# Sparse mixture of a graph network: results scattered to their nodes' places, weight copies on the vector engine

**Profiler page.** The page is one execution under the profiler, slowest core; times in us unless marked ns, Lnnn a source line. Parts: engine busy times, 40 slices in busy tenths (PEclk is TensorE's granted clock), DMA queues, the critical chain, the costliest instruction groups (busy, mean ns, idle before and its releaser), DMA issues.

```text
span 2529.6 us, 33484 instructions
## 1 busy us (share of the span) xinstructions
PE 2048.4 (81%) x10777; PEld 1569.8 (62%) x10777; DVE 1455.7 (58%) x3206; ACT 1146.9 (45%) x2655; POOL 975.2 (39%) x868
## 2 busy tenths in 40 slices
PE   3431266988988978999999997999899899989880
PEld 2421265887888866444444564688688688777760
DVE  8988656887987984777777366222212221364113
ACT  4300242444444443777777443465366456431330
POOL 2002767777777677777100005100000000027556
PEclk9655678999999986999999998999999999979995
DMA  8950052122122142677767143143244234302334
GB/s 316 339 161 1 9 182 60 25 81 64 30 76 64 36 130 79 171 188 196 193 186 185 47 124 90 55 116 108 69 125 119 76 95 128 107 28 75 116 104 117
DMA packets 296210, 282.59 MB, mean 112 GB/s; under 512 B 137552, under 2 KB 272851, under 8 KB 295311
## 3 DMA queue, kind: packets, MB, share of 16 engines
q1 hardware_dynamic: 263093, 266.16, 35.8%
q0 software_dynamic: 31744, 10.55, 2.2%
q10 hardware_dynamic: 1242, 4.25, 0.6%
HBM read 188.27 MB, written 101.43 MB: 115 GB/s over the span
## 4 chain that ended last, share of the span: by engine, by line
PE 54%; DVE 4%; POOL 3%; issue 2%; ACT 2%; DMA 2%; POOLq 0%; ACTq 0%; SPq 0%; DVEq 0%
PE bank L1315 18%; PE bank L1179 7%; PE bank L1172 7%; PE bank L1301 3%; PE bank L1342 3%; PE bank L1227 2%; PE bank L1478 2%; PE bank L1233 2%; POOL xs_d L944 2%; PE bank L1110 2%; PE bank L1488 2%; PE bank L1229 1%; POOL yg L964 1%; PE bank L1273 1%; DVE am L2331 1%
## 5 line engine op out<-in xcount | busy, mean ns | idle before, releaser
L879 POOL DMA_INDIRECT cells<-val,idx x672 | 742.6, 1105 | 441.4 <-DVEq L2240 202.4
L2331 DVE SCALAR_TENSOR_TENSOR am<-row,below_s,RA 128x500 fp32r<-128x500 f32 (+1 forms) x700 | 436.2, 676 | 52.6 <-PE bank L1110 52.1
L1110 PE MATMUL bank<-V,am 128*125 128x260 f32 x2500 | 387.1, 295 | 71.1 <-DVE am L2331 70.1
L1812 ACT ACTIVATE turn<-piece 128x458 fp32r<-128x458 f16 x525 | 306.8, 587 | 217.9 <-PE bank L1315 193.5
L1315 PE MATMUL bank<-turn,Z_hi 125*128 125x458 f32 x1050 | 397.5, 379 | 5.7 <-issue 5.7
L1110 PEld LDWEIGHTS bank<-V,am 128*125 128x125 f32 x2500 | 331.3, 189 | 106.9 <-DVE am L2331 101.2
L1315 PE MATMUL bank<-turn,Z_lo 125*128 125x458 f32 x1050 | 392.5, 374 | 0.0
L1724 ACT ACTIVATE side<-row,plus_s 128x500 f16<-128x500 f32 (+1 forms) x448 | 257.9, 656 | 5.8 <-DVE am L2528 5.7
L927 POOL TENSOR_TENSOR XT_lo<-xT_s,XT_hi 128x250 fp32r<-128x250 f32 x5 | 3.6, 721 | 628.8 <-ACT xT_s L1842 628.8
L2696 DVE TENSOR_TENSOR scaled<-bank,RD 128x458 f32<-128x458 f32 x42 | 24.7, 630 | 353.2 <-PE bank L1315 353.2
L1097 PE MATMUL bank<-V,a 128*125 128x260 f32 x1250 | 198.3, 293 | 31.4 <-ACT a L1627 27.6
(11 more groups left out here) (505 smaller groups left out, 2871.9 us busy)
## 6 DMA issues: line engine op xcount, KB each, us to landing
piece<-cells_t SPq DMA_DIRECT2D x105, 572.5 KB, 3.8
cells<-VR SPq DMA_DIRECT2D x25, 896.0 KB, 16.8
cells<-zeros SPq DMA_DIRECT2D x25, 896.0 KB, 30.8
cells_t<-strip SPq DMA_DIRECT2D x50, 400.0 KB, 4.8
RA<-cells SPq DMA_DIRECT2D x30, 625.0 KB
ring<-cells SPq DMA_DIRECT2D x30, 625.0 KB
cells<-val,idx POOLq DMA_INDIRECT x672
y_d<-ystage SPq DMA_DIRECT2D x38, 224.0 KB
```

The lines of the kernel that those rows point to most:

```text
L879: pool.indirect_dma_start(out=cells, out_offset=bass.IndirectOffsetOnAxis(ap=at, axis=0), in_=number, in_offset=None).then_inc(done, 16)
L1110: last = mm(bank[4 + d][0:P, 0:260], am[:, k % NY, d * P:(d + 1) * P], V[:, s, m % HEADS, :], start=i == 0, stop=i == T - 1)
L1812: fn(turn32[:, t % KQ, :], piece[t // KQ][:, t % KQ, :], ACT.Copy).then_inc(t32_rdy, 1)
L2331: stt(am[:, y % NY, 0:n], row1[:, m % 3, 0:n], below_s[:, s, h:h + 1], slot_of(c, s)[:, 0:n], ALU.is_ge, ALU.mult).then_inc(am_rdy, 1)
```

**Timings so far.**

| what | value |
|---|---|
| time, median of 3 runs | 2537.44 us (2534.03 to 2540.6) |
| the profiled execution's own time | 2531.35 us |
| its span | 2529.6 us |
| busy: PE, DVE, ACT, POOL | 81%, 58%, 45%, 39% |
| stretch 2349 to 2380: PE busy, POOL busy, DMA share | 29.33 of 31 us, 16.38 us, 0.40 |
| stretch 2380 to 2458: PE busy, DVE busy, POOL busy | 74.76, 14.87, 41.44 of 78 us |
| stretch 2458 to 2529.6: DVE busy, POOL busy | 19.41, 49.00 of 71.6 us |
| the same stretch: DMA share, rate | 0.42, 111 GB/s |

**Computes.**

```python
logits = tokens @ router_w.T
probs = softmax(logits)
rw, re = top_k(probs, 2)
rw = rw / maximum(rw.sum(-1, keepdims=True), 1e-12)
combine = zeros((N, 8)).at[arange(N)[:, None], re].set(rw)
out = tokens
for e in range(8):
    h = gelu(tokens @ w1[e] + b1[e])
    out = out + combine[:, e:e+1] * (h @ w2[e] + b2[e])
```

**Patch.** The rows in `xs_d` get a 257th number: the row's home, a row number in the second part of `ys_d`. All first choices are scattered ahead of all second choices; between the two, GpSimd waits for the first 20 scatters and adds to the homes. In each slot the vector engine takes the greater of the home and of a place of the slot's own (for empty rows) as an integer index, and GpSimd scatters the slot's results with it by one indirect DMA, in place of the plain store. The copies of weights move from GpSimd to the vector engine, in order with the sums. At the end the results lie in order of the nodes and are loaded plainly by SP, 16 DMAs in four groups; the accumulation goes by groups. The slot loads bring 1028 bytes a row instead of 1024.

```diff
-        xs_d = dram("xs_d", [7 * 128 * ZW // D, D])
-        ys_d = dram("ys_d", [SLOTS * 128, D])
+        xs_d = dram("xs_d", [SLOTS * 128, D + 1])
+        ys_d = dram("ys_d", [SLOTS * 128 + 2 * PAIRED * 128, D])
...
 (SP)
             for k in range(SLOTS):
-                sp.wait_ge(o_acc, 2 + T + k + 1)
-                sp.dma_start(ys_d[128 * k:128 * k + 128, :], ysl[:, k % YRING, :]).then_inc(ld_row[k % YRING], 16)
                 if k + XRING < SLOTS:
+                    sp.wait_ge(o_acc, 2 + T + k + 1)
                     load_slot(k + XRING)
+            for k in range(YRING):
+                sp.wait_ge(y_home[k], LD_Y[k] + 16 * len(range(k, SLOTS, YRING)))
+            for g in range(G - 1):
+                for w in range(2):
+                    first = 128 * (SLOTS + w * PAIRED + g * J)
+                    of = ys_d[first:first + 128 * J, :].rearrange("(j p) d -> p j d", p=128)
+                    spread(yg[:, g * J:g * J + J, w, :], of, y_in[g])
...
 (GpSimd)
+            pool.iota(place_i, pattern=[[128, SLOTS]], base=0, channel_multiplier=1).then_inc(numbered, 1)
             for k in range(2 * PAIRED):
-                w, j = k % 2, k // 2
+                w, j = k // PAIRED, k % PAIRED
+                if k == PAIRED:
+                    for i in range(3):
+                        pool.wait_ge(scat[i], LD_Y1[i])
+                    pool.tensor_scalar(xn_all[:, :, D], xn_all[:, :, D], float(128 * PAIRED), None, ALU.add).then_inc(numbered, 1)
+                    pool.wait_ge(numbered, 2)
...
-            pool.wait_ge(w1_split, 4)
             for k in range(SLOTS):
-                if k >= WRING:
-                    pool.wait_ge(o_acc, 2 + T + k - WRING + 1)
-                e = pool.value_load(expert_of[:, k:k + 1], min_val=0, max_val=7)
-                pool.tensor_copy(wring[:, k % WRING, :], FWA[:, bass.ds(e, 1), :].rearrange("p o n -> p (o n)")).then_inc(w1_split, 1)
-            for j in range(PAIRED):
...
-                for w in range(2):
-                    pool.indirect_dma_start(
-                        out=yg[:, j % GRING, w, :], out_offset=None, in_=ys_d,
-                        in_offset=bass.IndirectOffsetOnAxis(ap=slot_at[:, w, j:j + 1], axis=0)).then_inc(scat[j % 3], 16)
+                pool.wait_ge(o_acc, 2 + T + k + 1)
+                pool.indirect_dma_start(
+                    out=ys_d, out_offset=bass.IndirectOffsetOnAxis(ap=home_of[:, k % YRING:k % YRING + 1], axis=0),
+                    in_=ysl[:, k % YRING, :], in_offset=None).then_inc(y_home[k % YRING], 16)
...
 (vector engine)
+            ts(xn_all[:, :, D], slot_row[0:P, 0:PAIRED], 128.0 * SLOTS - 1.0, None, ALU.add)
...
+            def weights_of(k):
+                e = dve.value_load(expert_of[:, k:k + 1], min_val=0, max_val=7)
+                dve.tensor_copy(wring[:, k % WRING, :], FWA[:, bass.ds(e, 1), :].rearrange("p o n -> p (o n)")).then_inc(w1_split, 1)
+            dve.wait_ge(numbered, 1)
+            dve.tensor_copy(place[:, :], place_i)
+            dve.wait_ge(w1_split, 4)
+            for k in range(WRING):
+                weights_of(k)
             for k in range(SLOTS):
                 dve.wait_ge(o_mm, T + k + 1)
                 if k >= YRING:
-                    dve.wait_ge(ld_row[k % YRING], ST_Y[k % YRING] + 16 * (k // YRING))
+                    dve.wait_ge(y_home[k % YRING], LD_Y[k % YRING] + 16 * (k // YRING))
+                tt(home_of[:, k % YRING:k % YRING + 1], xsl[:, k % XRING, D:D + 1], place[:, k:k + 1], ALU.max)
                 tt(ysl[:, k % YRING, :], bank[4 + k % 2][:, 0:D], wring[:, k % WRING, 4 * D + 2:WS], ALU.add).then_inc(o_acc, 1)
+                if k + WRING < SLOTS:
+                    dve.wait_ge(o_acc, 2 + T + k + 1)
+                    weights_of(k + WRING)
-            for j in range(PAIRED):
-                n = J + j
-                dve.wait_ge(scat[j % 3], LD_Y[j % 3] + 32 * (j // 3 + 1))
-                stt(X[:, n, :], yg[:, j % GRING, 0, :], mass[:, j:j + 1], X[:, n, :], ALU.mult, ALU.add).then_inc(pre_acc, 1)
-                dve.wait_ge(pre_acc, done + 2 * j + 1)
-                stt(X[:, n, :], yg[:, j % GRING, 1, :], mass2[:, j:j + 1], X[:, n, :], ALU.mult, ALU.add).then_inc(pre_acc, 1)
+            for g in range(G - 1):
+                dve.wait_ge(y_in[g], IN_Y[g] + 64)
+                for w, part in enumerate((mass, mass2)):
+                    for j in range(g * J, g * J + J):
+                        if w:
+                            dve.wait_ge(pre_acc, done + 2 * J * g + j % J + 1)
+                        stt(X[:, J + j, :], yg[:, j, w, :], part[:, j:j + 1], X[:, J + j, :], ALU.mult, ALU.add).then_inc(pre_acc, 1)
```

More of the change, by code:

```diff
@@ L79 @@
 WS = 2 * D + 2 * D + 2 + D
-XRING, YRING, WRING, GRING = 5, 3, 3, 8
+XRING, YRING, WRING = 5, 3, 3
 LAST_OF = [min(T - 1, (CW * g + CW - 1) // 128) for g in range(NG)]
@@ L191, in build_model @@
         Wself = below(2 * D).rearrange("p (k n) -> p k n", k=2)
-        VR, (V,), (_, FW, ring2, hid, ystage, V2, V2a, tab2, onehot2, onehot2f, virt2, virt2s), (_, _, ybuf_a, _, _, _, ybuf_b, _, diagt), (XT, *piece, turn32, Z_lo, Wagg, over_j, over_i, over, over_rest), (xn_all, _, FWA, W1_hi, W1_lo, b2_1, gates1_T), (_, _, yg) = shared(
+        VR, (V,), (_, FW, ring2, hid, ystage, V2, V2a, tab2, onehot2, onehot2f, virt2, virt2s), (_, _, ybuf_a, _, _, _, ybuf_b, _, diagt), (XT, *piece, turn32, Z_lo, Wagg, over_j, over_i, over, over_rest), (xn_all, _, FWA, W1_hi, W1_lo, b2_1, gates1_T), (yg,) = shared(
             "VR", T * 1040,
@@ L203, in build_model @@
                ("over_i", [32, CW], BF16), ("over", [32, 3, D], BF16), ("over_rest", [32, D], FP32)],
-            [("xn_all", [P, T, D], FP32), ("xn_rest", [128, 2 * CC - T * D], FP32), ("FWA", [128, 8, WS], FP32), ("W1_hi", [128, 8 * 2 * D], F32R),
+            [("xn_all", [P, PAIRED, D + 1], FP32), ("xn_rest", [128, 2 * CC - PAIRED * (D + 1)], FP32), ("FWA", [128, 8, WS], FP32), ("W1_hi", [128, 8 * 2 * D], F32R),
              ("W1_lo", [128, 8 * 2 * D], F32R), ("b2_1", [8, D], FP32), ("gates1_T", [8, J, P], FP32)],
-            [("xn_b", [128, 2 * CC], FP32), ("FWA_b", [128, 8, WS], FP32), ("yg", [P, GRING, 2, D], FP32)])
+            [("yg", [P, PAIRED, 2, D], FP32)])
         AM, (am, a32), (am2, side, RT), (ylate,), (Z_hi,), (XT_hi, XT_lo, hh1_all, xsl) = shared(
@@ L212, in build_model @@
             [("Z_hi", [P, T, D], F32R)],
-            [("XT_hi", [128, 2, 640], F32R), ("XT_lo", [128, 2, 640], F32R), ("hh1_all", [128, 4 * J * P], FP32), ("xsl", [128, XRING, D], FP32)])
+            [("XT_hi", [128, 2, 640], F32R), ("XT_lo", [128, 2, 640], F32R), ("hh1_all", [128, 4 * J * P], FP32), ("xsl", [128, XRING, D + 1], FP32)])
         SC, (_, onehot1), (row1, Eh, EA, O, XC), (row2, R0, R1), (RD, scaled), (wring, _, ysl), (_, xn_s, xT_s) = shared(
@@ L227, in build_model @@
         columns_f = sb("columns_f", [32, CW])
+        home_of = sb("home_of", [128, 8], I32)
+        place = sb("place", [128, SLOTS])
         event_j = sb("event_j", [128, 32])
@@ L337, in build_model @@
         slot_at = idx2[0:P, 0, 0:2 * PAIRED].rearrange("p (w t) -> p w t", w=2)
+        place_i = idx2[:, 1, 64:64 + SLOTS]
         expert_of = idx2[0:1, 1, 0:SLOTS]
@@ L399, in build_model @@
         landed2 = sem("landed2")
+        numbered = sem("numbered")
         strip_in = [sem(f"strip_in{k}") for k in range(2)]
@@ L483, in build_model @@
         LD_X = [LD_A3[k] + 32 * sum(q % NBUF == k for q in range(KEPT)) for k in range(XRING)]
-        ST_Y = [16 * len(range(k, CHUNKS * HEADS, 3)) + (16 * len(range(k, CHUNKS, 2)) if k < 2 else 0) for k in range(YRING)]
         LD_Y = [SCAT[2][k] + 16 * len(range(k, 2 * PAIRED, 3)) for k in range(3)]
+        LD_Y1 = [SCAT[2][k] + 16 * len(range(k, PAIRED, 3)) for k in range(3)]
+        y_home, y_in = scat, ld_a[0:G - 1]
+        IN_Y = [LD_X[g] + 16 * len(range(g, SLOTS, XRING)) for g in range(G - 1)]
         NZ1 = ACELLS // 2 // (128 * ZW)
@@ L661, in _ @@
                 load_group(0, i)
-            xs_z = xs_d.rearrange("(k p n) d -> k p (n d)", k=7, p=128)
+            xs_z = xs_d.rearrange("(p r) d -> p (r d)", p=128)
             for k in range(7):
-                sp.dma_start(xs_z[k], zeros).then_inc(z_row, 16)
+                part = xs_z[:, k * ZW:min((k + 1) * ZW, SLOTS * (D + 1))]
+                sp.dma_start(part, zeros[:, 0:part.shape[1]]).then_inc(z_row, 16)
             for c in range(CHUNKS):
@@ L811, in load_slot @@
             def load_slot(k):
-                if k >= XRING:
-                    sp.wait_ge(NORM[3]["tr"], T + k - XRING + 1)
                 sp.dma_start(xsl[:, k % XRING, :], xs_d[128 * k:128 * k + 128, :]).then_inc(ld_a[k % XRING], 16)
@@ L945, in _ @@
                     out=xs_d, out_offset=bass.IndirectOffsetOnAxis(ap=slot_at[:, w, j:j + 1], axis=0),
-                    in_=xn_all[:, J + j, :], in_offset=None).then_inc(scat[k % 3], 16)
```

(23 more changed lines are left out.)

**Predicted.** The prediction took the last 250 us as a chain of scatters, slots paced mostly by TensorE, and an end of 40 indirect gathers. Scatters +5, slots +1.5 and end -34 gave about -28 us: 2509 us, 2498 to 2528 in 8 of 10 cases.

**Outcome.** Run time went down by 1.7%.

| | before | after |
|---|---|---|
| median | 2535.74 us (4 runs, 2531.17 to 2540.6) | 2492.03 us (4 runs, 2489.11 to 2494.72) |
| ratio after/before | | 0.9831, 95% interval 0.9816 to 0.9845 |
| span of the profiled execution | 2529.6 us | 2487.1 us |

The kernel is 1.7% faster, 43 us at this ratio.

What follows compares the result with a forecast made beforehand.

Steps and rivals of the forecast that it cites:

- the end after the last slot: From the last sum to the kernel's end: 71.7 us before, about 38 us after, 34 us less.
- the estimate for the loads: Plain loads at the end: 5.1 MB in four groups at 260 GB/s, 5 us a group.
- landing of the last scatter and the start of the loads: Start of the end stretch: about 5.2 us until the last scatter home has landed.
- first accumulation: In the end stretch, the first group of loads arrives after some 7 us.
- all accumulations: In the end stretch, 40 accumulations of 0.485 us keep step with the loads, about 20 us.
- stores and loads in each other's way: In the end stretch, stores and loads hinder each other for 1 or 2 us.
- the change acts only in the last 250 us: Whole kernel: the change acts after the dense experts end at about 2344 us, in scatters, slots and end.
- The slots: The 47 slots: TensorE sets most of the pace, 2.27 us a slot at present; +0 to +3 us in all.
- The copy was sized well: Weight copy on the vector engine in each slot: 0.8 to 0.9 us for 1282 elements, some 2.1 us a slot.
- The scatters into the slots: Scatters before the slots: GpSimd waits for landings, adds to the places, plus an iota: about +5 us in all.
- The strongest way to the slower side: Slots: copy of 1.4 to 2.1 us and costly register load, 3.1 us a slot, +39 us, about 2548 us; slower 0.04.

**Why the prediction was right in direction and too small.**

**The main cause, as forecast: the end after the last slot.** Before, GpSimd issued 40 indirect gathers one after the other, one every 1.53 us, and from the start of the last sum to the end of the span it took 72.1 us. With the results already in the nodes' order, 16 plain loads issued by SP do it, and the stretch took 33.9 us: 38.2 of the 42.5 us between the two profiled spans. GpSimd's issues paced it, not the bytes: none of the 40 gathers waited for the landing of another, 35 followed the one before after 0.30 us, and the DMA share was 0.42. The kernel before with half the gathers left out, and so half their bytes too, lost 26.4 us of its end. In the kernel after, the loads and four groups of accumulations run side by side at a DMA share of 1.05 and 266 GB/s over 23 us, the first stores among them; 260 GB/s was the estimate for the loads.

**The end was still put too long, 38 us against 33.5 from the last sum's end.** Term by term, in us: landing of the last scatter and the start of the loads 5.2 forecast, 3.0 measured (2453.64 to 2456.67; the scatter itself took 2.42 us from issue to landing where a scatter into the slots' table had shown 4.92); first accumulation after 7 us forecast, 7.4 measured; all accumulations 20 forecast, 19.0 measured; store 3.8 forecast, 4.0 measured; and the 1.5 us put in for stores and loads in each other's way did not show as a time of its own. The Trainium skill, page "DMA: Bandwidth & Descriptors", section "Anatomy of one DMA — SWDGE (gpsimd) path", gives a fixed 2.0 us plus the bytes at 436 GB/s for a DMA issued from GpSimd, an estimated 2.3 us for the 131 kB of a slot. The 2.42 us agree with it, the 4.92 us do not.

**The step that failed: that the change acts only in the last 250 us.** The first table's new shape also changed its zero fill, some 1,900 us earlier (lines that the shortened diff leaves out), and the sum had no term for it. In the old form each of the seven fills wrote one stretch of 917 kB, the DMA engines moved 402 GB/s meanwhile, and GpSimd's small scatters of graph cells, which the next chunk needs, stood still for 6.56 us. In the new form each fill writes 128 separated pieces, the engines move 302 GB/s, and the longest such wait is 0.3 us. The first chunk took 157.1 to 159.0 us in the three kernels with the old fill and 152.2 to 153.8 us in the five with the new one. With the new tables and fill put alone into the kernel before, the time fell by 7 us (ratio 0.9972, interval 0.996 to 0.9984). With the form of the fill alone the wait went away too, but the ratio was 0.9988 (0.9973 to 1.0002), so the share of the tables' sizes in the 7 us is not settled. Nor is the size of the piece in this comparison: the profiled executions of before and after differ by 6.8 us ahead of the first scatter, but another kernel with the very same early part (the copies back on GpSimd) had its first scatter at 2282.9, no earlier than the kernel before at 2282.6. Without the early part the forecast still lacked 8.5 us: 4.5 in the end, 2.0 in the slots and their ramp, 2.0 in the scatters.

**The slots: 1.0 us shorter against 0 to 3 us longer forecast, and near it by luck.** I took TensorE for the pace of the slots (2.27 us each) and allowed 0 to 3 us of loss. The copy of the weights on GpSimd had a part in that pace, as it ended 0.1 us ahead of the first layer that read it: the kernel before with the copies alone moved to the vector engine ran its slots in 95.5 us instead of 103.0 and was 9 us faster (ratio 0.9964). The copy was sized well, 0.83 us against an estimate of 0.8 to 0.9. In the kernel after most of this is given back, 102.0 us, for a reason that was not in my list: GpSimd's scatter of the slot's result and the vector engine's copy get in each other's way. With plain stores instead of the scatters every copy is back at 0.83 us and the slots take 96.6 us. Two errors of mine, the gain and the loss, nearly cancelled. The pace of the kernel after can be added up from its timeline. A slot with the long copy takes 0.42 us for the sum, 0.87 to the copy and 1.00 for it, less 0.01 as the next sum starts just before its end: 2.28 us. A slot with the short copy takes 0.41, 0.76 and 0.83, and 0.23 more until the next sum starts: 2.23 us. With plain stores the same pairs take 1.99 and 2.23 us. The vector engine is now nearly the whole limit: of 80 us, 77.4 go to its sums, maxima and copies and to the gaps between sum and copy, and 2.7 to idle time ahead of the maxima, 1.7 of them waiting for TensorE. The Trainium skill, page "SBUF — State Buffer", section "SBUF: two separate sides", says that the vector engine in a two-port mode and GpSimd exclude each other from a shared pair of ports, and that GpSimd cannot write descriptors meanwhile. The trace bears out that each delays the other, the copy by 0.17 us and the issue by 0.47 us, less than a whole instruction; the lengthened issue ended 0.12 us after the copy (2411.61 against 2411.49). That these ports are the reason no run here shows.

**The move of the copies was worth having beside the scatters.** With the copies put back on GpSimd the kernel took 2502.36 us, 10 us above 2492.03. I had expected 40 to 55 us there, by adding a register load of 0.7 us and 0.3 us of issue to copy and scatter; the copy started 0.01 us after the scatter ahead of it, and GpSimd needs 2.41 us a slot.

**The scatters into the slots: +3.0 us against +5 forecast.** Waiting for the first twenty to land cost 2.84 us of idle time and the added sum on the column of places 0.31 us; the iota, 0.17 us, came ahead of the first scatter. The last scatter landed after 4.18 us instead of 4.92.

**The strongest way to the slower side** needed a copy of 1.4 to 2.1 us; it took 0.81 to 1.02. All pieces of the two profiled executions together: 6.8 us less in the early part, not forecast, and 4.5 in the end, 2.0 in slots and ramp and 2.0 in the scatters beyond the forecast, which is the way from -27.2 (the forecast's terms, unrounded) to -42.5 us.

**What to carry to other kernels.**

Where a software-issued engine hands out many indirect DMAs after all other work has ended, count its issues, not the bytes; an indirect write behind each step of a busy pipeline can make the reading at the end plain. Follow a changed shape to every place that touches the table, its zero fill too: a bulk transfer can hold up small ones on which the next stage waits, and here another form of it did not. Before a helper engine is called free, follow one buffer around its ring: a copy that ends 0.1 us ahead of its reader has a part in the pace, however idle its engine looks.

**What the runs showed of the hardware.**

- Indirect DMAs of 125 to 128 rows of 1 KB took 2.42 us (results scattered home, the last one), 4.18 us (slots' table, after) and 4.92 us (slots' table, before) from the start of the issue to landing. What makes the difference was not tried.
- While seven fills between DRAM tables ran, the DMA engines moved 402 GB/s with one stretch for each fill, and 302 GB/s (332 in the kernel before with the new form alone) with 128 pieces of 7168 bytes; only in the first form did scatters of two bytes a row wait for 6.6 us.
- Between the end of its sum and the start of its copy, where it waits for the sum and loads a register, the vector engine idled 0.76 us in every slot, and 0.87 us in every second slot beside GpSimd's scatters; on GpSimd a copy with the same load started 0.01 us after the issue ahead of it.
- GpSimd's issue of a scatter took 0.97 us, and 1.44 us where the vector engine's fp32 copy within SBUF began 0.49 us after the issue did. Where the copy began 0.59 us after it, the issue kept its 0.97 us and the copy took 1.00 us instead of 0.83.
